# Attention results of two head groups brought to token rows together, and small scale and variance operations made by GpSimd

**Profiler page.** The page is one execution under the profiler, slowest core; times in us unless marked ns, Lnnn a source line. Parts: engine busy times, 40 slices in busy tenths (PEclk is TensorE's granted clock), DMA queues, the critical chain, the costliest instruction groups (busy, mean ns, idle before and its releaser), DMA issues.

```text
span 195.4 us, 4306 instructions; the slowest of 8 cores (194.8 to 195.4 us)
## 1 busy us (share of the span) xinstructions
PE 181.8 (93%) x1524; PEld 145.3 (74%) x1524; DVE 162.2 (83%) x341; ACT 103.5 (53%) x198; POOL 99.7 (51%) x142
## 2 busy tenths in 40 slices
PE   5999999998999999987799999997999999999992
PEld 2365886767576678674588989796899998997882
DVE  6898979999899999999989999997556485589751
ACT  3429767898669868653106151153561528644450
POOL 6239797879946799858656664415000003002251
PEclk9999999999999999999999999999999999999999
DMA  6805527724200200820000106400243004200101
GB/s 146 265 19 158 165 67 207 197 76 140 78 1 0 77 1 3 243 79 0 5 2 0 54 3 184 139 4 1 81 133 116 6 1 95 70 5 0 54 0 54
DMA packets 11860, 14.30 MB, mean 73 GB/s; under 512 B 1280, under 2 KB 10688, under 8 KB 11840
## 3 DMA queue, kind: packets, MB, share of 16 engines
q1 hardware_dynamic: 8960, 8.20, 13.8%
q10 hardware_dynamic: 1824, 3.48, 6.8%
q0 software_dynamic: 1056, 2.36, 4.6%
HBM read 7.15 MB, written 0.52 MB: 39 GB/s over the span
## 4 chain that ended last, share of the span: by engine, by line
PE 64%; DVE 27%; issue 5%; ACT 1%; POOL 1%; DVEq 0%; ACTq 0%
PE ps L757 7%; DVE negm L1270 6%; PE ps L946 6%; PE ps L793 6%; PE ps L991 5%; PE ps L975 4%; PE ps L899 4%; PE ps L874 4%; PE ps L808 3%; PE ps L826 3%; PE ps L834 3%; DVE work L558 3%; PE ps L870 3%; PE ps L829 3%; DVE q_neg L547 2%
## 5 line engine op out<-in xcount | busy, mean ns | idle before, releaser
L1270 DVE TENSOR_REDUCE negm<-ps 128x4 f32<-128x768 f32 (+4 forms) x40 | 38.9, 1001 | 1.7 <-PE ps L839 0.9
L1082 ACT ACTIVATE work<-ps 128x1024 f32<-128x1024 f32 (+3 forms) x40 | 32.0, 827 | 10.4 <-PE ps L874 7.3
L681 POOL TENSOR_TENSOR ln_rs<-ln_ve,neg_half 128x1 f32<-128x1 f32 x16 | 10.3, 644 | 46.7 <-DVE ln_ve L1176 46.6
L757 PE MATMUL ps<-identb 128*128 128x512 bf16 x94 | 26.1, 407 | 2.2 <-POOLq L636 2.2
L568 POOL TENSOR_TENSOR work<-work,q_scale 128x768 f32<-128x768 f32 (+4 forms) x18 | 17.7, 986 | 18.1 <-DVE work L559 17.5
L1014 ACT ACTIVATE work<-ps 128x256 f32<-128x256 f32 (+3 forms) x38 | 16.3, 435 | 9.9 <-PE ps L899 6.3
L554 POOL TENSOR_TENSOR work<-work,q_inv 128x768 f32<-128x768 f32 (+4 forms) x18 | 17.5, 970 | 0.0
L757 PEld LDWEIGHTS ps<-identb 128*128 128x128 bf16 x94 | 9.1, 103 | 11.2 <-issue 2.2
L899 PE MATMUL ps<-work 128*32 128x256 f32 (+3 forms) x352 | 17.4, 321 | 0.0
L826 PE MATMUL ps<-rows 127*128 127x128 f32 (+3 forms) x64 | 15.7, 355 | 1.0 <-DVE negm L1270 0.7
L865 PE MATMUL ps<-rows 128*128 128x256 f32 (+1 forms) x96 | 15.9, 296 | 0.1
(11 more groups left out here) (144 smaller groups left out, 508.3 us busy)
## 6 DMA issues: line engine op xcount, KB each, us to landing
rows<-qk SPq DMA_DIRECT2D x48, 128.0 KB, 2.7
w_first<-in_w_gu POOLq DMA_DIRECT2D x1, 1536.0 KB, 8.2
work<-in_w_att ACTq DMA_DIRECT2D x2, 512.0 KB, 5.4
work<-in_w_qkv ACTq DMA_DIRECT2D x2, 384.0 KB, 5.1
work<-in_w_gu SPq DMA_DIRECT2D x2, 384.0 KB, 6.0
w_gu_h<-in_w_dn POOLq DMA_DIRECT2D x1, 768.0 KB, 5.8
work<-in_w_dn ACTq DMA_DIRECT2D x2, 352.0 KB, 3.1
work<-in_x SPq DMA_DIRECT2D x2, 256.0 KB, 4.4
```

The lines of the kernel that those rows point to most:

```text
L757: pe.matmul(ps[:, bank, :], identb[:, :], repeated(identb, 4), start=True, stop=True, skip_group_check=True)
L1082: act.activation(dst, head_columns(s, n, heads)[:, :, skip:n], ACT.Exp, scale=HD ** -0.5)\
L1270: dve.tensor_reduce(dst, src, AX_X, ALU.max, negate=True).then_inc(sems["max_done"], 1)
```

**Timings so far.**

| | us |
|---|---|
| median of three runs (197.1 to 197.55) | 197.26 |
| the profiled execution, its own time | 197.48 |
| its span, first to last instruction, slowest core | 195.4 |
| busy in it: TensorE (PE) | 181.8 |
| VectorE (DVE) | 162.2 |
| ScalarE (ACT) | 103.5 |
| GpSimd (POOL) | 99.7 |

**Reference program.**

```python
def fp4_quant_dequant(x):                      # blocks of 16 along the last dim
    scale = jnp.maximum(jnp.max(jnp.abs(xb), axis=-1, keepdims=True) / 6.0, 1e-12)
    xn = xb / scale
    idx = jnp.searchsorted(_MID, jnp.abs(xn))
    q = _GRID[idx] * jnp.sign(xn) * scale      # grid 0, .5, 1, 1.5, 2, 3, 4, 6
...
x = x + causal_attention(layernorm(layernorm(x)), gamma, beta, w_qkv)
x = x + fp4_linear(silu(fp4_linear(n, w_gate)) * fp4_linear(n, w_up), w_down)   # n = layernorm(x)
x = x + window_attention(layernorm(x), Wq, bq, Wk, bk, Wv, bv, Wo, bo)
x = x + int_ffn(layernorm(x), w_gate, w_up, w_down)
```

**Patch.** The results of two head groups stand side by side in `oT_raw`, are transposed into one whole PSUM bank, and are divided by their row sums in one pair of VectorE operations, two times per block instead of four. In a quantisation VectorE makes the block maximum and its reciprocal; GpSimd makes both the scale and the inverse scale from them, bounded by the floor. GpSimd also makes the scaled variance of a layer norm, ahead of its power. The last two weight pieces are quantised without their 64 columns of padding, and the orders of all engines are written anew; TensorE's hold 77 filler matmuls, those of before 94.

```diff
@@ -47,6 +47,7 @@
+NO = NG // 2
...
@@ -130,79 +131,78 @@
...
-exp.1.3.3@4 wt.5.0@1 pv.1.3.0@2 pv.1.3.1 pv.1.3.2 pv.1.3.3 u.1.2@5 out.1.3@0 u.1.3@1 hT.1.0@5 wt.5.1@0 warm.15@3
-dn.1.0@0 hT.1.1@4 warm.12@3 tpF.2.0@7 dn.1.1 warm.1@3 u.2.0@1 hT.1.2@7 u.2.1@4 dn.1.2@6 hT.1.3@1 warm.1@3 tp.2.0@3
...
+exp.1.3.1@2 exp.1.3.2@6 exp.1.3.3@4 pv.1.3.0@1 pv.1.3.1 pv.1.3.2 pv.1.3.3 tpF.1.1@0 out.1.1@4 wt.5.0@7 wt.5.1@2
+warm.2@5 u.1.2@4 u.1.3@2 hT.1.0@0 warm.8@6 dn.1.0@2 hT.1.1@0 warm.8@6 tpF.2.0@0 dn.1.1 warm.1@6 u.2.0@4 hT.1.2@6
...
@@ -215,7 +215,9 @@
 
 def unit_before(step):
 
-    return ("u", step[1], step[2] - 2) if step[0] == "u" else c_before(step, 2)
+    if step[0] == "u":
+        return ("u", step[1], step[2] - 2) if step[2] >= 2 else ("u", step[1] - 1, step[2] + 2)
+    return c_before(step, 2)
 
 
 def holder(step):
...
@@ -426,7 +428,7 @@
         ln_mv = [sb(f"ln_mv{i}", [P, T, 2]) for i in range(2)]
         ln_ve = [sb(f"ln_ve{i}", [P, T]) for i in range(2)]
         ln_rs = [sb(f"ln_rs{i}", [P, T]) for i in range(2)]
-        rsum = sb("rsum", [P, T, GH])
+        rsum = sb("rsum", [P, T, 2 * GH])
         q_blocks = (48, 48, BLK, BLK, 24, 20, 24, 20)
         q_scale, q_inv = ([sb(f"{name}{i}", [P, n]) for i, n in enumerate(q_blocks)] for name in ("q_scale", "q_inv"))
         q_neg = [sb(f"q_neg{i}", [P, n, 2]) for i, n in enumerate(q_blocks)]
...
@@ -447,7 +449,7 @@
         sizes = [("xres0", T * E), ("xres1", T * E), ("xh", T * E), ("xhF", T * E), ("o_tok", T * E),
                  ("probs", NSLOT * 1024), ("hq0", IC0 * P), ("hq1", IC0 * P), ("h_raw0", I0), ("h_raw1", I0),
                  ("f_tanh0", HALVES[0][1]), ("f_tanh1", HALVES[1][1]), ("raw0", IC0 * P), ("raw1", IC0 * P), ("q_exp", HALVES[0][1]),
-                 ("oT_raw", HS), ("v_pad", 2 * T * NH * 2 * HD)]
+                 ("oT_raw", 2 * HS), ("v_pad", 2 * T * NH * 2 * HD)]
         work = sb("work", [P, sum(n for _, n in sizes)])
         at_off, off = {}, 0
         for name, n in sizes:
...
@@ -540,17 +546,17 @@
 
 
 
-        def quant_scale(link, w, src, floor):
+        def quant_largest(link, w, src):
             n = src.shape[-1] // BLK
             v = nc.vector
-            link(v.tensor_reduce(q_inv[w][:, 0:n], blocks(src), AX_X, ALU.max, apply_absolute_value=True))
-            link(v.tensor_scalar(q_neg[w][:, 0:n, 0], q_inv[w][:, 0:n], -1.0 / (6.0 * TIE_DOWN), -floor / TIE_DOWN, ALU.mult,
-                                 ALU.min))
-            return v.reciprocal(q_inv[w][:, 0:n], q_neg[w][:, 0:n, 0])
-
-        def quant_divide(eng, w, xn):
+            link(v.tensor_reduce(q_scale[w][:, 0:n], blocks(src), AX_X, ALU.max, apply_absolute_value=True))
+            return v.reciprocal(q_neg[w][:, 0:n, 0], q_scale[w][:, 0:n])
+
+        def quant_divide(eng, link, w, xn, floor):
             n = xn.shape[-1] // BLK
-            eng.tensor_scalar(q_scale[w][:, 0:n], q_neg[w][:, 0:n, 0], -TIE_DOWN, None, ALU.mult)
+            link(eng.tensor_scalar(q_inv[w][:, 0:n], q_neg[w][:, 0:n, 0], -6.0 * TIE_DOWN, -TIE_DOWN / floor, ALU.mult,
+                                   ALU.max))
+            eng.tensor_scalar(q_scale[w][:, 0:n], q_scale[w][:, 0:n], 1.0 / 6.0, floor, ALU.mult, ALU.max)
             return eng.tensor_tensor(blocks(xn), blocks(xn), per_block(q_inv[w], n), ALU.mult)
 
         def round_by(link, xn, unit_of):
...
@@ -678,12 +684,14 @@
                 elif kind in ("ln", "lnF") and step[3] == 0:
                     w, t = int(kind == "lnF"), step[2]
                     pool.wait_ge(*at("momentsF" if w else "moments", step))
+                    scale, shift = (1 + EPS, EPS * EPS) if kind == "ln" and att(i)[0] == 0 else (1.0, EPS)
+                    pc.link(pool.tensor_scalar(ln_ve[w][:, t:t + 1], ln_mv[w][:, t, 1:2], scale, shift, ALU.mult, ALU.add))
                     pool.tensor_tensor(ln_rs[w][:, t:t + 1], ln_ve[w][:, t:t + 1], neg_half[:, :], ALU.pow)\
                         .then_inc(sems["rstdF" if w else "rstd"], 1)
                 elif kind == "xq" and step[3] == 1:
                     t = step[2]
                     pool.wait_ge(*at("qx1", ("xq", i, t, 0)))
-                    quant_divide(pool, 2 + t, xhF[:, t, :]).then_inc(sems["qx2"], 1)
+                    quant_divide(pool, pc.link, 2 + t, xhF[:, t, :], TINY_SCALE).then_inc(sems["qx2"], 1)
                 elif kind == "xq" and step[3] == 3:
                     t = step[2]
                     pool.wait_ge(*at("qx3", ("xq", i, t, 2)))
...
@@ -706,7 +714,7 @@
                         .then_inc(sems["h1_last"], 1)
                 elif kind == "out":
                     s = att(i)[1]
-                    cols = slice(step[2] * GH * HD, (step[2] + 1) * GH * HD)
+                    cols = slice(step[2] * 2 * GH * HD, (step[2] + 1) * 2 * GH * HD)
                     pool.wait_ge(*at("o_ready", step))
                     pool.tensor_tensor(xres[s][:, :, cols], xres[s][:, :, cols], o_tok[:, :, cols], ALU.add)\
                         .then_inc(sems["x_att"], 1)
...
@@ -719,10 +727,10 @@
                                        ALU.add).then_inc(sems["xb_ready"], 1)
                 elif kind == "wq" and step[2] == 1:
                     pool.wait_ge(*at("wq1", ("wq", i, 0)))
-                    quant_divide(pool, i % 2, piece(i)[0]).then_inc(sems["wq2"], 1)
+                    quant_divide(pool, pc.link, i % 2, weights_of(i), TINY_SCALE).then_inc(sems["wq2"], 1)
                 elif kind == "wq" and step[2] == 4:
                     pool.wait_ge(*at("wq3", ("wq", i, 3)))
-                    w, tiles = piece(i)
+                    w = weights_of(i)
                     quant_scaled(pool, i % 2, w, w).then_inc(sems["wq_ready"], 1)
                 elif kind == "wt":
                     pool.wait_ge(*at("wt_hi", step))
...
@@ -902,13 +910,15 @@
                     if final:
                         bank_reader[banks] = [at("oT_ready", step)]
                 elif kind == "out":
-                    pe.wait_ge(*at("oT_ready", ("pv", i, step[2], key_tiles(i)[-1])))
-                    for t in range(T):
-                        last = pe.transpose(ps[:, s, t * P:(t + 1) * P], oT_raw[:, t * P:(t + 1) * P], ident[:, :])
+                    pe.wait_ge(*at("oT_ready", ("pv", i, 2 * step[2] + 1, key_tiles(i)[-1])))
+                    for u in range(2):
+                        for t in range(T):
+                            last = pe.transpose(ps[:, s, (2 * t + u) * P:(2 * t + u + 1) * P], oT_raw[:, u, t * P:(t + 1) * P],
+                                                ident[:, :])
                     last.then_inc(sems["oT_tok"], 1)
                     bank_reader[banks] = [at("o_ready", step)]
                 elif kind == "tpO":
-                    pe.wait_ge(*at("o_ready", ("out", i, NG - 1)))
+                    pe.wait_ge(*at("o_ready", ("out", i, NO - 1)))
                     t = step[2]
                     for c in range(EC):
                         last = pe.transpose(by_chunk(s)[:, c, t * P:(t + 1) * P], o_tok[:, t, c * P:(c + 1) * P], ident[:, :])
...
@@ -1101,10 +1110,9 @@
                     copy(nm[par][:, :], ps[0:GH, s, 0:HS]).then_inc(sems["nm_round"], 1)
                 elif kind == "pv":
                     act.wait_ge(*at("pv_done", step))
-                    if pv_last:
-                        act.wait_ge(*at("oT_tok", ("out", *pv_last[1:3])))
-                    pv_last = step
-                    copy(oT_raw, ps[:, s, 0:HS]).then_inc(sems["oT_ready"], 1)
+                    g = step[2]
+                    act.wait_ge(*at("oT_tok", ("out", i, g // 2 - 1) if g >= 2 else ("out", i - 1, NO - 1)))
+                    copy(oT_raw[:, g % 2, :], ps[:, s, 0:HS]).then_inc(sems["oT_ready"], 1)
                 elif kind == "tpO":
                     act.wait_ge(*at("xT_psO", step))
                     of = slice(step[2] * P, (step[2] + 1) * P)
...
@@ -1168,12 +1176,10 @@
             dve.memset(unit[:, :], 1.0).then_inc(table_in, 1)
             dve.memset(table_exp[:, 0:1], 0.0).then_inc(table_in, 1)
 
-            def moments(w, t, src, twice):
+            def moments(w, t, src):
 
                 ch.link(dve.bn_stats(ln_st[w][:, t, :], src[:, t, :]))
-                ch.link(dve.bn_aggr(ln_mv[w][:, t, :], ln_st[w][:, t, :]))
-                scale, shift = (1 + EPS, EPS * EPS) if twice else (1.0, EPS)
-                return dve.tensor_scalar(ln_ve[w][:, t:t + 1], ln_mv[w][:, t, 1:2], scale, shift, ALU.mult, ALU.add)
+                return dve.bn_aggr(ln_mv[w][:, t, :], ln_st[w][:, t, :])
 
             def normalised(w, t, dst, src):
 
...
@@ -1274,15 +1280,15 @@
 
                     if i and g == 0:
                         if att(i - 1)[0] == 0:
-                            dve.wait_ge(*at("x_att", ("out", i - 1, NG - 1)))
+                            dve.wait_ge(*at("x_att", ("out", i - 1, NO - 1)))
                         else:
                             dve.wait_ge(*at("xT_psO", ("tpO", i - 1, T - 1)))
```

(73 more changed lines are left out.)

79 lines of the change are left out of this document (20 added, 59 removed).

**Estimate beforehand.** VectorE and TensorE were taken to share the chain that ended last (TensorE 64%, VectorE 27%). Terms -3.9 + 1.5 - 0.9 - 1.2 = -4.5 us, from 197.3 to 192.8 us, 8 times in 10 between 189.0 and 196.8.

**Effect.** The edit cost 2.0% of the run time.

The kernel after the change takes 201.22 us (200.79 to 202.07 in four runs); before, beside it, 197.35 us. The ratio is 1.0202, with a 95% interval of 1.0161 to 1.0243: slower by 3.9 us. The profiled execution took 200.79 us; its span on the slowest core was 199.0 us, and the other cores lie between 197.5 and 198.5 us. In some executions of three of the experiments, cores ran most of the span at a granted clock of about 0.85; the time of such an execution is not compared, and of its spans only those of cores with a mean clock above 0.98 are.

A forecast was written before the change was run, and what follows sets the result against it.

The forecast's parts named there:

- The relief of VectorE: Scale operations of the quantisations (L547) leave VectorE, mid-kernel; about 3.9 us off the chain that ended last.
- The price on GpSimd: One small GpSimd operation per removed scale operation; five or six estimated to land on the chain, +1.5 us.
- The variance: Layer norms' variance operation (16 x 0.15 us) only changes engines within the same dependent chain; counted as nothing.
- The joined results: One reciprocal and product pair (0.25, 0.42 us) replaces two; 2.5 us saved in all, perhaps 0.9 on the chain.
- Fewer fillers and new orders: TensorE's fillers fall from 94 to 77; 1.2 us back where quantisation of the hidden activations ends sooner.
- After 140 us: Late in the kernel TensorE is full and the transposes stay as many; next to nothing expected.
- its rival: Each quantisation queues on GpSimd mid-kernel; joined results and reordered queues add waits: 198.5 us; chance of slower 0.12.
- Its condition: The rival's premise: GpSimd already four fifths busy in the middle of the kernel (16.1 us of 20).

**Why the prediction was wrong: the work that GpSimd got set the end.**

The forecast was 192.8 us, with a chance of 0.82 for faster; the kernel takes 201.22 us, 3.9 us more than before. The main cause is the small operations that went to GpSimd: 18 of the quantisations' scales and 16 of the layer norms' variances. With the same operations taken off VectorE and not given to GpSimd, the kernel takes 193.4 us; given to GpSimd, with the orders and the separate results of before, 202.83 us. That is 9.4 us for 34 operations, which take 0.2 to 0.4 us each where nothing disturbs them.

**The relief of VectorE came out in size: forecast −3.9 us, measured −4.1.** Without the scale and variance operations and with nothing put in their place the kernel took 193.4 us beside 197.47 for before. The agreement is in part luck: the forecast counted the scale operations alone, and this kernel also spares VectorE the variances and both engines the padding; the scales by themselves were not tried. Nor was the time what the forecast took it for. In the kernel before, the four scale operations on the chain took 0.80 to 1.99 us each, 4.5 us together (3.9 is the page's rounded 2%). One of 48 columns takes 0.20 us in the mean, and each of the four ended within 0.1 us after an operation of GpSimd that ran beside it. So most of this time looks like VectorE held up by GpSimd, which the change loads further; that is read from the timelines and was not tried.

**The price on GpSimd was forecast at +1.5 us, five or six scale operations on the chain, and at nothing for the variances; together it is 9.4 us.** This is the term that was mis-sized, and with it the sign of the sum. GpSimd's busy time rose by 11.7 us between those two kernels, and the end by four fifths as much. It gathered in many places: with the operations on GpSimd, VectorE's steps come 4.0 us later at 79 us and 8.4 us later at 102, a stretch in which hidden activations are quantised. In the chain that ended last, GpSimd had 1% before; it has 22% after. Before, VectorE waited 0.3 us in all for GpSimd's multiply ahead of the rounding; with the operations left out it waits 2.8 us there, with them on GpSimd 7.4 us, in seven waits: GpSimd, loaded further, became the engine that these quantisations wait for. With the scales alone moved the kernel took 198.35 us: +0.9 us where the two terms of the forecast, −3.9 and +1.5, make −2.4.

**The variance was counted as nothing, since it "only changes engines within the same dependent chain"; alone it costs 3.2 us** (200.79 us with nothing but the variances moved). The step looked at the 0.15 us of the operation and not at what runs beside it in its new place. Where both engines are busy, at the layer norm among the weights' rounding, the GpSimd operation on one column (0.19 us when undisturbed) takes 0.81 us and the power behind it 1.29 instead of 0.57 us, beside two-input rounding operations of VectorE that began first. VectorE's normalisation then comes after the start of GpSimd's next multiply, and takes 1.58 instead of 0.41 us. Before, the power began ahead of the rounding, and the normalisation ahead of the multiply: there it was the order of starts that changed. VectorE's lag grows by 1.3 us in that place, from 1.5 to 2.8; the other parts of the 3.2 us were not followed. The Trainium skill, "SBUF — State Buffer", section "Who interferes with whom", says that VectorE and GpSimd share a pair of ports as an exclusive lock, that a VectorE instruction with two SBUF inputs contends for it with a GpSimd instruction that reads SBUF, that tensor_scalar can contend in a two-port mode, and that "Issue order, not op shape, decides who blocks." The trace agrees: the same normalisation takes 0.41 us when it starts first and 1.58 us when it starts 0.07 us after the multiply.

**In the measured kernel that delay reached TensorE.** Ahead of the first feed-forward block, the two operations took 0.72 and 1.22 us and the normalisation 1.47; TensorE idled 2.73 us, and its granted clock then fell to 1.2 GHz for 3.4 us. The Trainium skill, "TensorE: Matmul & The Clock Gate", section "What's actually happening", gives 1.2 GHz as the clock of an idle or cold TensorE; the trace agrees, matmuls of 384 columns going from 0.34 to 0.52 us, and their starts from 0.17 to 0.32 us apart. The lag behind the kernel before was 2.9 us at the start of these matmuls and 4.4 us at their end, and 4.0 us at the end of the kernel, though it rose to 7.3 and fell to 2.9 us in between. With the variance back on VectorE they begin at 70.16 us on a core whose clock stayed up, as they did before at 70.23, and the median core's span falls from 198.5 to 195.3 us. A swap of two steps that shortens the wait, or eleven more fillers, each take about 1.1 us off the median span of the cores that kept their clock; the kernel's own time, with cores at a clock of about 0.85 in all executions but one, fell in neither case.

**The joined results were forecast at −0.9 us and show no gain.** The two operations came out at 0.25 and 0.42 us, as estimated, and VectorE is busy 2.5 us less; but the kernel with the moved operations took 203.24 us with joined results and 202.83 us without, which can't be told apart. While the next quantisation step waits for GpSimd, a shorter VectorE operation only lengthens the wait: argued from those waits, not tried without the moved operations.

**Fewer fillers and new orders were forecast at −1.2 us.** The orders as a whole gave about 2.0 us: the complete change with the orders of before takes 203.24 us. How much of that the fillers made was not tried by itself. The clock fell behind that TensorE wait with the new orders only: with the old ones every core's mean clock was 0.995 or more, and the kernel with the moved operations lost 5.4 us all the same. So the lower clock is not what the loss needs.

**After 140 us next to nothing was expected, and little changed there:** the lag was 4.2 us at 150 us and 4.0 at the end.

The forecast named this outcome as its rival, GpSimd as the queue that each quantisation waits in, at 198.5 us; it came, at a larger size. Its condition, GpSimd busy four fifths of the middle, was in the profile of before.

What stays open: with the variance back on VectorE the kernel still takes 2.1 us more than before (199.7 us where no core stood at about 0.85), while the median core is only 0.3 us above. In the profiled execution the clock of its slowest cores fell at about 10 and 71 us, that of others didn't; what tips a core one way or the other was not found. How far the delays are VectorE and GpSimd holding each other up, and how far plain queueing on GpSimd, was seen at single places and not added up.

**To carry to other kernels.**

An operation that moves from one busy engine to another is to be priced in its new place: what runs beside it there, which of the two starts first, and which long operations come after it in that engine's queue. Here an engine with 1% of the chain that was four fifths busy in the stretch had no room. Look, too, whether an operation takes longer than its size asks for: it may be waiting for the very engine that is to get it. Take the work away from the loaded engine without giving it to the other, to learn what the relief is worth, and then see how much of that the move gives back. The time freed here came back as waits for the loaded engine, so look at what ends the relieved engine's idle time, not at its busy time alone.
